# Bias rows of a three-layer conditioned stack moved from TensorE to GpSimd, ScalarE and the setup, with bias and scores in one ring

### What does this kernel compute?

```python
h = gelu(x @ Wi[e] + bi[e]);  o = h @ Wo[e] + bo[e]                 # bo: a row for each expert
out = gelu(x @ w1 + b1) @ w2 + b2                                   # branch 0, 1; branch 2 has three layers
x = _ln(src) * (1.0 + scale) + shift
q, k, v = x @ Wq + bq, x @ Wk + bk, x @ Wv + bv                     # 16 heads of 16
scores = q @ k.T / sqrt(16) + attention_bias;  scores = where(mask, -inf, scores)
ctx = softmax(scores) @ v
x = x + (ctx @ Wo + bo)
h = _ln(x) * g2 + beta2
ff = gelu2(h @ W1 + b1) @ W2 + b2                                   # gelu2(x) = x * sigmoid(1.702 x)
return x + ff
```

### What was edited?

TensorE's bias products go. GpSimd adds the expert's bo, the branch's last bias, bo and b2 to the rows that the residual sum will use (`biased`). ScalarE writes the MLP's first bias into the PSUM bank (`seed`), on which the hidden product then adds up. In the setup g2 is multiplied into W1, beta2 @ W1 is added to b1, and bv @ Wo to bo. ScalarE makes the mask instead of VectorE. `bias_ring` has seven buffers, the sum of scores and bias is written back into it, and `x_scores` goes; a bias buffer comes free when its scores have been transposed. The orders of the streams on all engines are others.

```diff
 ORDER = {
-    "PE": "gfhghhrghhghhfghhghhhhgghhghhrrhhhfhhhfrfrhhrfhhfhrhhrhhhrhhrrhhfrhfhh",
-    "ACT": "rhrrhrrhffhrhgfhgrhghhgrhhghhfhhfhfrhfhrhh",
+    "PE": "hhfhhfhhhhfrrhhfrhfhhhghhghhrhhghhhhhhgrgrhhgghhrgghhrfhhhhfrrhhfr",
+    "ACT": "rhrhrfhrrhfrrrhfrhfrfhhfhrfrhfhhrhghhghhhgrhghg",
...
-SKIP = {"PE": (2, 56, 27), "ACT": (4, 33, 28), "DVE": (5, 31, 32), "POOL": (0, 0, 2), "SP": (3, 20, 3)}
+SKIP = {"PE": (9, 101, 37), "ACT": (13, 56, 55), "DVE": (12, 53, 47), "POOL": (4, 0, 6), "SP": (10, 42, 4)}
...
-        NBIAS, NX, NPROBS = 4, 4, 5
+        NBIAS, NPROBS = 7, 5
         bias_ring = sb("bias_ring", [P, NBIAS, 2, S])
-        x_scores = sb("x_scores", [P, NX, 2, S])
...
             def load_bias(u):
                 if u >= NBIAS:
-                    e.wait_ge(sem["max_made"], 2 * (u - NBIAS) + 2)
+                    e.wait_ge(sem["turned"], u - NBIAS + 1)
...
-            def open_bank(n, sel):
-
-                mm(pD[:, n, :, :], sel.to_broadcast([P, P]), bias_rows[:, :].unsqueeze(1).to_broadcast([P, T, H]), start=True)
...
+                for k in range(K):
+                    mm(pD[:, TAIL, 0, :], col("L3_cond_bv", k).to_broadcast([P, P]),
+                       staged_weight(W_AT["Wo"] + k * H)[:, 0:H], k == 0)
+                for j in range(M):
+                    for k in range(K):
+                        last = mm(pD[:, TAIL, 1, j:j + 1], staged_weight(W_AT["W1"] + k * FF + j * P)[:, 0:P],
+                                  col("L3_cond_beta2", k), stop=True)
+                last.then_inc(sem["pe_folded"], 1)
...
-                    open_bank(SUM_F, select[:, 0, b:b + 1])
...
-                open_bank(SUM_F, select[:, 1, b:b + 1])
...
-                open_bank(BANK["v"], v_sel)
...
-                open_bank(SUM_T, o_sel)
...
                 def hidden(m2):
-                    if m2 == 0:
-                        e.wait_ge(sem["x3_hi"], b + 1)
-                    else:
-                        e.wait_ge(sem["gated"], 4 * b + m2)
-                    for n in range(2):
-                        mm(pD[:, TAIL, n, :], bias_rows[:, n * P:(n + 1) * P],
-                           hid_sel[:, m2:m2 + 1].to_broadcast([P, S]), start=n == 0)
-                    to_turned(TAIL, "W1", FF, 2 * P * m2, xc_parts, (sem["x3_lo"], b + 1), start=False).then_inc(sem["w1"], 1)
+                    e.wait_ge(sem["x3_lo"], b + 1)
+                    e.wait_ge(sem["hid_seeded"], 4 * b + m2 + 1)
+                    to_turned(TAIL, "W1", FF, 2 * P * m2, xc_parts, start=False).then_inc(sem["w1"], 1)
...
-                    if m2 == 0:
-                        open_bank(SUM_T, ff_sel)
...
+                act(flat(mask_add[:, b % 2, :, :]), flat(mask_u8[:, :, :]), ACT.Copy, scale=MASKED).then_inc(sem["mask_made"], 1)
...
-                affine_T(TAIL, gated[:, 0, :, :], [col("L3_cond_g2", k) for k in range(K)],
-                         [col("L3_cond_beta2", k) for k in range(K)], xc_hi, "x3", b)
-                yield
+                act(flat(xc_hi[:, :, :]), flat(pD[:, TAIL, :, :]), ACT.Copy).then_inc(sem["x3_hi"], 1)
+                yield
+
+                def seed(m2):
+
+                    if m2 == 0:
+                        e.wait_ge(sem["x3_lo"], b + 1)
+                    else:
+                        e.wait_ge(sem["gated"], 4 * b + m2)
...
+                    act(pD[:, TAIL, :, :], cols[:, col_at["L3_cond_b1"] + 2 * m2:col_at["L3_cond_b1"] + 2 * m2 + 2]
+                        .unsqueeze(2).to_broadcast([P, 2, S]), ACT.Copy).then_inc(sem["hid_seeded"], 1)
...
                     for t in range(T):
                         e.tensor_tensor_reduce(
-                            x_scores[:, xn, t, :], pS[:, t, :], bias_ring[:, n, t, :], 1.0, -3.4e38,
-                            ALU.add, ALU.max, row_max[:, xn, t:t + 1]).then_inc(sem["max_made"], 1)
+                            bias_ring[:, n, t, :], pS[:, t, :], bias_ring[:, n, t, :], 1.0, -3.4e38,
+                            ALU.add, ALU.max, row_max[:, n, t:t + 1]).then_inc(sem["max_made"], 1)
...
+            def biased(rows, bias, name):
+                e.tensor_tensor(rows[:, :, :], rows[:, :, :], bias.unsqueeze(1).to_broadcast([P, T, H]), ALU.add).then_inc(sem[name], 1)
+
             def wide(b):
+                e.wait_ge(sem["x0_turned"], b + 1)
+                e.wait_ge(sem["dma_norm1"], 16 * (b + 1))
+                biased(x_nat, norm1[:, 2, :], "x0_biased")
+                yield
                 root("wide", b, 1e-12)
                 yield
 
             def front(b):
+                e.wait_ge(sem["y1_turned"], b + 1)
+                e.wait_ge(sem["dma_brow"], 16 * (b + 1))
+                biased(y_nat, branch_row[:, :], "y1_biased")
+                yield
                 for i in range(2):
                     root("front", 2 * b + i, 1e-5)
                     yield
+                e.wait_ge(sem["x2_turned"], b + 1)
...
+                biased(res[:, b % 3, :, :], o_row[:, :], "x2_biased")
+                yield
...
             def tail(b):
                 root("tail", b, 1e-5)
+                yield
+                e.wait_ge(sem["ffn_in_made"], b + 1)
+                e.wait_ge(sem["dma_bcast"], 64)
+                biased(res[:, b % 3, :, :], ff_row[:, :], "x3_biased")
                 yield
```

More of the change, by code:

```diff
@@ L54 @@
 SEMAPHORES = (
[L56 to L67, removed]
+    "dma_angles", "dma_ints", "dma_consts", "dma_idx", "dma_cols", "dma_bcast", "dma_ada", "dma_b_ada", "dma_mod",
+    "dve_set", "dve_angles", "act_sine", "act_emb", "dve_rot", "dve_cols",
+    "pe_mod", "dve_mod", "pe_folded", "dve_folded", "dve_zeros", "dve_eye", "pool_set", "pool_ident",
+    "dma_w0", "dma_w1", "dma_w2", "dma_w3", "dma_w4", "act_w", "dve_w",
+    "dma_x", "dma_chosen", "dma_norm1", "dma_norm3", "dma_brow", "dma_mask", "dma_out", "dma_spill", "dma_raw0", "dma_raw1", "dma_raw2", "dma_raw3", "dma_stack0",
+    "dma_stack1", *(f"dma_bias{n}" for n in range(7)),
[3 rows of a table added]
+    "v_made", "mask_made",
     "scored", "max_made", "subtracted", "turned", "exp_made", "valued", "ctx_copied", "ctx_turned", "rden_made", "ctx_made",
-    "dve_tail", "dve_xo", "ctxT", "ctx_hi", "ctx_lo", "wo", "ffn_in_made", "ffn_turned", "x3_aff", "x3_hi", "x3_lo",
-    "w1", "tanh", "gated", "ffn_hi", "ffn_lo", "w2", "out_made",
+    "dve_tail", "dve_xo", "ctxT", "ctx_hi", "ctx_lo", "wo", "ffn_in_made", "ffn_turned", "x3_biased", "x3_hi", "x3_lo",
+    "hid_seeded", "w1", "tanh", "gated", "ffn_hi", "ffn_lo", "w2", "out_made",
     "wide_var", "wide_eps", "wide_rstd", "front_var", "front_eps", "front_rstd", "tail_var", "tail_eps", "tail_rstd")
@@ L150, in conditioned_stack @@
         ffn_in = sb("ffn_in", [P, T, H])
-        norm1 = sb("norm1", [P, 2, H])
+        norm1 = sb("norm1", [P, 3, H])
+        branch_row = sb("branch_row", [P, H])
+        o_row = sb("o_row", [P, H])
+        ff_row = sb("ff_row", [P, H])
         norm3 = sb("norm3", [P, 2, H])
@@ L165, in conditioned_stack @@
         cols = sb("cols", [P, NCOL])
[L166 to L175, removed]
         idx = sb("idx", [1, 3, NB], I32)
@@ L206, in slots @@
         def slots(tile):
-            return [flat(tile[:, 2 * n:2 * n + 2, :, :].rearrange("p a b c -> p a (b c)")) for n in range(2)]
-        staging = [*slots(x_scores), *slots(probs), *slots(bias_ring)]
+            return [flat(tile[:, n:n + 2, :, :].rearrange("p a b c -> p a (b c)")) for n in range(0, tile.shape[1] - 1, 2)]
+        staging = [*slots(probs), *(slots(bias_ring)[n] for n in (2, 0, 1))]
         NSTAGE = len(staging)
-        R_BRANCH, R_O, R_FF, R_V, R_HID = E, E + 3, E + 4, E + 5, E + 6
         def col(name, n=0):
@@ L218, in conditioned_stack @@
         NPIECE = -(-NW // PIECE)
-        SCALED = ((0, W_AT["Wq"], 1.0), (W_AT["Wq"], W_AT["Wk"], SCORE_SCALE), (W_AT["Wk"], W_AT["W2"], 1.0), (W_AT["W2"], NW, 0.5))
+        SCALED = ((0, W_AT["Wq"], 1.0), (W_AT["Wq"], W_AT["Wk"], SCORE_SCALE), (W_AT["Wk"], W_AT["W1"], 1.0),
+                  *((W_AT["W1"] + k * FF, W_AT["W1"] + (k + 1) * FF, col("L3_cond_g2", k)) for k in range(K)),
+                  (W_AT["W2"], NW, 0.5))
         def runs(i):
@@ L228, in runs_before, with staged_weight @@
             return sum(1 for i in range(NPIECE) for a0, _, _ in runs(i) if a0 < at)
+        W1_FIRST, W1_LAST = W_AT["Wo"] // PIECE, (W_AT["W2"] - 1) // PIECE
+        def staged_weight(at):
+            return staging[stage(at // PIECE)][:, at % PIECE:]
         def staged(i, a0, a1):
@@ L270, in sync_program @@
             load(as_int, a["ints"].partition_broadcast(P), "dma_ints")
-            load(consts[:, :], a["consts"], "dma_consts")
+            load(freq[:, :], a["freq"], "dma_consts")
             load(idx[0:1, :, :].rearrange("a b c -> a (b c)"), a["ints"].rearrange("(a b) -> a b", a=1), "dma_idx")
@@ L304, in load_norm3, with load_branch_row @@
                 load(flat(norm3[:, :, :]), mod_rows[b].partition_broadcast(P), "dma_norm3")
```

(104 more changed lines are left out.)

90 lines of the change are left out of this document (34 added, 56 removed), and 3 rows, old and new, of the table SEMAPHORES.

### What did one profiled run look like?

How to read it: one execution, slowest core, us unless ns; L and a number is a source line. 1 busy time by engine, 2 the same in 40 slices (tenths; PEclk the granted TensorE clock), 3 DMA queues, 4 the chain that set the end, 5 groups by cost and what they waited for, 6 DMA issues and landing times.

```text
span 2234.7 us, 43515 instructions
## 1 busy us (share of the span) xinstructions
PE 2019.8 (90%) x14515; PEld 1734.1 (78%) x14735; DVE 1564.3 (70%) x5410; ACT 1315.6 (59%) x2086; POOL 123.0 (6%) x268
## 2 busy tenths in 40 slices
PE   4689999999999999999999999999999999999986
PEld 3578778887877888777888777878777788778765
DVE  5466777777777677777766777767777767777764
ACT  3356566665656666566666665666656566565532
POOL 1000000000000000000000000000000000000000
PEclk8789999999999999999999999999999999999988
DMA  6355545545455455555445455545555545554440
GB/s 231 93 169 154 170 151 174 147 158 178 148 162 162 127 173 167 168 157 166 148 152 167 149 167 172 154 147 180 160 169 167 167 136 164 176 162 148 121 139 22
DMA packets 217606, 347.52 MB, mean 156 GB/s; under 512 B 29139, under 2 KB 115443, under 8 KB 217364
## 3 DMA queue, kind: packets, MB, share of 16 engines
q1 hardware_dynamic: 217364, 344.37, 50.3%
HBM read 285.51 MB, written 58.79 MB: 154 GB/s over the span
## 4 chain that ended last, share of the span: by engine, by line
PE 62%; DVE 12%; DMA 8%; issue 6%; SPq 6%; ACT 5%; DVEq 0%; POOL 0%; ACTq 0%; POOLq 0%
PE pD L426 41%; DMA out<-res 8%; PE pX L641 8%; PE pS L426 7%; SPq L267 5%; DVE x_scores L1132 3%; PE pC L426 3%; ACT gelu_out L738 2%; PE pD L431 2%; DVE x_scores L918 2%; DVE res L921 2%; ACT hid L738 1%; PE pC L661 1%; DVE res L915 1%; DVE xc_lo L915 1%
## 5 line engine op out<-in xcount | busy, mean ns | idle before, releaser
L1132 DVE CUSTOM_DVE_ANT_0 x_scores<-pS,bias_ring 128x256 f32<-128x256 f32 x1024 | 391.1, 420 | 222.2 <-PE pS L426 208.1
L738 ACT ACT_TABLE_LOAD x347 | 445.2, 1283 | 34.7 <-PE pD L426 28.0
L738 ACT ACTIVATE probs<-pX 128x512 f32<-128x512 f32 x512 | 305.1, 596 | 258.3 <-PE pX L641 253.4
L641 PE MATMUL pX<-ident,x_scores 128*128 128x128 f32 x2048 | 325.2, 282 | 60.3 <-DVE x_scores L918 58.4
L641 PEld LDWEIGHTS pX<-ident,x_scores 128*128 128x128 f32 x2048 | 235.8, 143 | 130.3 <-DVE x_scores L918 98.8
L918 DVE TENSOR_SCALAR x_scores<-x_scores,row_max 128x256 f32<-128x256 f32 x1024 | 315.7, 351 | 18.3
L426 PE MATMUL pS<-k_stack,q_stack 96*128 96x256 f32 x1024 | 305.8, 381 | 0.0
L426 PE MATMUL pD<-x,raw 128*128 128x256 f32 x1024 | 243.8, 381 | 3.6 <-ACT gelu_out L738 2.9
L426 PE MATMUL pD<-raw,gelu_out 128*128 128x256 f32 x1024 | 241.6, 379 | 0.0
L426 PEld LDWEIGHTS pS<-k_stack,q_stack 96*128 96x128 f32 x1024 | 199.5, 195 | 23.4
L426 PEld LDWEIGHTS pD<-raw,gelu_out 128*128 128x128 f32 x1024 | 189.9, 190 | 23.5
(11 more groups left out here) (152 smaller groups left out, 3676.3 us busy)
## 6 DMA issues: line engine op xcount, KB each, us to landing
bias_ring<-in_fside SPq DMA_DIRECT2D x512, 256.0 KB, 3.0
raw<-in_experts SPq DMA_DIRECT2D x128, 512.0 KB, 6.6
q_spill<-hid SPq DMA_DIRECT2D x96, 256.0 KB, 3.4
k_spill<-hid SPq DMA_DIRECT2D x96, 256.0 KB, 3.3
q_stack<-q_spill SPq DMA_DIRECT2D x128, 192.0 KB, 3.2
k_stack<-k_spill SPq DMA_DIRECT2D x64, 384.0 KB, 5.3
x_nat<-in_x SPq DMA_DIRECT2D x32, 256.0 KB, 7.7
norm<-in_expert_rows SPq DMA_DIRECT2D x32, 256.0 KB, 7.6
```

The source lines that it names most:

```text
L641: last = e.transpose(pX[:, k, t * P:(t + 1) * P], x_scores[:, u % NX, t, k * P:(k + 1) * P], ident[:, :])
L738: return e.activation(o, i, func, bias=bias, scale=scale)
L1132: e.tensor_tensor_reduce(x_scores[:, xn, t, :], pS[:, t, :], bias_ring[:, n, t, :], 1.0, -3.4e38, ALU.add, ALU.max, row_max[:, xn, t:t + 1 ...
```

### How long did it take before?

| | before |
|---|---|
| median of 3 runs | 2240.01 us (2234.26 to 2244.13) |
| the profiled execution's own time | 2236.58 us |
| its span in the trace | 2234.7 us |
| TensorE matmuls busy | 2019.8 us (90%) |
| TensorE weight loads busy (they overlap the matmuls) | 1734.1 us (78%) |
| VectorE busy | 1564.3 us (70%) |
| ScalarE busy | 1315.6 us (59%) |
| GpSimd busy | 123.0 us (6%) |
| mean granted clock of TensorE, as a share of full speed | 0.979 |

### Did it help?

Faster: a run takes 3.6% less time than it did.

| | before | after |
|---|---|---|
| median | 2241.28 us (4 runs, 2234.26 to 2244.13) | 2160.07 us (4 runs, 2158.48 to 2163.10) |
| ratio to before, 95% interval | | 0.9644, 0.9618 to 0.9669 |
| span in the trace | 2234.7 us | 2159.0 us |

The change saves 81 us, 3.6%. The forecast of 2145 us was 15 us too low; the measured time lies in its range of 2095 to 2205 us.

The account below looks back on a forecast made before the run. The prediction took TensorE's matmuls, 93.6% busy between 190 and 2000 us, to set the pace. It summed 2240 - 126 + 19 + 15 = 2148 us and predicted 2145 us, range 2095 to 2205.

Parts of the forecast that it names:

- the bias products: TensorE's matmuls for hidden layer, bo, b2, bv, expert's and branch's bias: taking them off saves 126 us of matmul time.
- ScalarE's copies: Copies into PSUM ahead of hidden products, 597 ns each: 32 stops each grow by one copy, adding 19 us.
- a longer start: Pipeline fill: streams staggered by about one round more, adding 15 us.
- the new order's own gain: Order of the streams: no gain entered in the sum, only the longer fill's cost of 15 us.
- GpSimd's additions: Four additions a batch item on GpSimd, where their rows wait for a long product anyway: counted at nothing.
- less work on TensorE shortens the time one for one: Between 190 and 2000 us TensorE, 93.6% busy, sets the pace, so 126 us less matmul time comes off in full.
- The 32 stops at the gate: TensorE's stops at VectorE's gate, 16.5 us before: each grows by one ScalarE copy, 19 us together.
- The slow case: All 128 copies waited for, each behind a 1283 ns table load: adds 241 us, ends at 2355; slower had chance 0.08.

### Why the prediction came out near, and which of its steps were wrong

The forecast was 2145 us and the time 2160.07, but much of that nearness is luck. The forecast took 126 us off for the bias products, put 19 us on for ScalarE's copies and 15 for a longer start, and counted the new order's own gain and GpSimd's additions at nothing. The largest of these terms were wrong and partly cancelled. The main cause of the saving is that the bias products left TensorE in an arrangement (order of the streams, buffers, setup) in which the time that they free does not return as waits; neither part does it alone. With the products taken out of the kernel before and nothing else changed, the time fell by 21 us. With the whole change made but products of the same shapes, which add nothing, put back on TensorE, it fell by 23 us. With both it fell by 81 us: in the new arrangement the products are worth 57 us, in the old one 17 to 21.

**The bias products were counted at 126 us of TensorE's time; they are worth 57.** The forecast added the busy time of their groups: 58.8, 38.8 and 28.5 us. A matmul's busy time runs from its start to its modelled end, and the next matmul has started long before that. TensorE's timeline before shows a product of 512 columns that takes 0.40 us, with its successor 0.23 us later:

```profile
1003.44 0.40 PE L426 MATMUL pD<-bias_rows,select 128*128 128x512 f32 x1
1003.67 1.89 PE L426 MATMUL pD<-raw,gelu_out 128*128 128x256 f32 x8
```

and a pair of 256 columns that takes 0.47 us, with its successor 0.30 us later:

```profile
1068.84 0.47 PE L426 MATMUL pD<-sels,bias_rows 128*128 128x256 f32 x2
1069.14 0.28 PE L426 MATMUL pD<-xc_hi,w_hi 128*128 128x256 f32 x1
```

Put back into the new order as products that add nothing, they had 123.7 us in their own rows, raised TensorE's total busy time by 63.8 us and the time by 57.5 us. Taken out of the old order they lowered that total by 45.5 us. The distances from start to start add up to some 78 us in the trace of the kernel before, so even they are more than the total shows. The Trainium skill's page "Perfetto Trace Analysis", section "Tensor Engine Instruction (MATMUL, LD_WEIGHTS)", says of these ends that "the TE profile time is a model, not a measurement"; the two pairs of rows above, where a matmul starts inside its predecessor, fit with that, though they do not prove it: work that overlaps would look the same.

**That less work on TensorE shortens the time one for one.** The forecast took TensorE's busy share of 93.6% as a sign that its work alone sets the pace. With the products alone taken out of the kernel before, TensorE had 45.5 us less to do and the kernel took 2219.75 us, 21 less: about half returned as longer waits. In the new arrangement the step nearly holds, 57.5 us of time for 63.8 us of work.

**The new order was counted only as a cost; it also removes a long wait.** An item came every 65.76 us before and every 62.27 after, 108 us over 31 intervals. The products account for 57 of these, and GpSimd's additions and the copies took 27 back (below), so by subtraction some 78 us came from the rest: the order, the seven buffers, the mask on ScalarE and what moved into the setup. One part of it is isolated: before, the second norm of an item waited until the store of the item three back had landed (VectorE idle for 41.6 us ahead of it), and TensorE then waited for the norm, 48.6 us in 29 stops. With a fourth buffer, the order and the products as they were, the old kernel took 2189.48 us, 52 less. In the new order that wait of TensorE is absent. The wait stood in the trace of the kernel before, but the forecast weighed only the waits that the change names.

What the rest does beyond that wait is seen in whole times. With products back on TensorE the new kernel took 2217.60 us; less the 29 and 4 us that the additions and copies cost, that is an estimate of 2185 us, if they cost the same there, close to the 2189.48 of the old order with a fourth buffer; the longer start is included. So with the products in place the rest gave little beyond the freed wait. What it gave is that taking the products off then counted 57 us, and in the old order with a fourth buffer only 17. Which part of the rest does this was not tried apart. It fits that TensorE's waits for `xc_hi`, `hid` and the gate (results of ScalarE and VectorE) fell from 57 to 10 us; but other waits grew, and TensorE's idle time in the whole run was 215 us before and 212 after.

**GpSimd's additions were counted at nothing; they cost 29 us.** They are indeed nearly always done before anyone asks for their result: VectorE waits for one of them 4.5 us in the whole run. But they slow VectorE. Without them the kernel takes 2131.16 us instead of 2160.07. The timeline of the kernel after shows how, GpSimd first, then VectorE:

```profile
1022.31 1.43 POOL L1235 TENSOR_TENSOR x_nat<-x_nat,norm 128x512 f32<-128x512 f32 x1
```

```profile
1022.52 1.69 DVE L1041 TENSOR_SCALAR ffn_in<-res,tail_mean_var,tail_rstd 128x256 f32<-128x256 f32 x2
```

The addition runs to 1022.31 + 1.43 = 1023.74 us. Of the two operations the first lasted 1.37 us instead of 0.41 and ended at 1023.89, 0.15 us behind the addition; the second had its usual length. All 29 of these normalisations that began inside an addition, and 26 of the 27 subtractions of the row maximum that did (the other began in its last 60 ns), ended so, 0.15 us behind it. Their means grew from 409 to 839 ns and from 351 to 373 ns. Of 126 subtractions that were already under way when an addition began, 125 kept their length; additions that began beside such an operation took 1.43 us (median), the others 1.27. Not only operations on one tensor are hit: three that read two tensors from SBUF and began well inside an addition ended 0.28 us behind it. Operations that read PSUM kept their length beside an addition (the reading of the scores 418 ns, 420 before), and so did the norm's statistics, which read one tensor from SBUF. The subtraction is what TensorE's transposes wait for, and those waits went from 97.3 to 74.3 us when the additions were left out.

The Trainium skill's page "SBUF — State Buffer", section "Who interferes with whom", says that VectorE's `tensor_scalar` can take a port pair shared with GpSimd and that the one that comes second is blocked for the whole of the other's instruction; the 55 operations above, which ended 0.15 us behind the addition, agree.

**The copy ahead of the hidden product was counted at 19 us; it costs about 4, if anything.** Leaving the 128 copies out gave 2156.17 us, and TensorE waited for them 5.4 us in all. The 32 stops at the gate, 16.5 us (which stand in the row of the hidden layer's bias products, not of ScalarE), did not grow by a copy each: they went, and without the copies there was one of 1.4 us. So the new arrangement ended these stops, copies or not. The slow case, in which all 128 copies are waited for, did not come: four were. Its 2355 us had also left out the 15 us of the longer start, with which it is 2370.

**The longer fill was counted at 15 us; by the clock it is 33, and what it costs lies below that.** The first item's tail came at 201.0 us instead of 170.9, and the end after the last tail grew by 2.5. But ahead of the first tail and behind the last TensorE idles only 10.7 us longer (65.6 to 76.4); in the rest it works, partly on the MLPs of experts that it did later before. So that the 15 us were too low is not shown. The first scores in PSUM are read at 124.8 instead of 92.9 us, before and after (the view by tile, first 300 us; first start is the first number behind the lengths):

```profile
L1132 DVE CUSTOM_DVE_ANT_0 x_scores<-pS,bias_ring x102: 393/420/427, 92.9 to 296.4; 128x256 f32<-128x256 f32 x102
```

```profile
L1142 DVE CUSTOM_DVE_ANT_0 bias_ring<-pS,bias_ring x88: 392/420/425, 124.8 to 296.2; 128x256 f32<-128x256 f32 x88
```

TensorE's timeline in the kernel after shows what stands ahead of them, the new setup products from 49.69 us, then nearly the whole expert MLP of the second item, and only then the transposes for the first item's q, k and v (`ident,res`), which before came at 58.10 us:

```profile
49.69 2.04 PE L441 MATMUL pD<-probs,cols 128*128 128x256 f32 x4 [2.48 <-DMA probs<-in_weights]
...
58.22 1.09 PE L441 MATMUL pD<-ident,x_nat 128*128 128x128 f32 x4
60.15 3.75 PE L441 MATMUL pD<-x,raw 128*128 128x256 f32 x8 [0.84 <-ACT x L746]
...
79.31 0.60 PE L441 MATMUL pD<-ident,res 128*128 128x128 f32 x4
```

The setup products and their wait take 58.2 - 47.2 = 11 us, the second item's MLP some 20, which is work that only moved. This is read from the timeline; neither was taken out by itself.

The terms by the traces, between the first tail and the last: products -57, GpSimd's additions +25 (0.80 us an item), copies +2, and by subtraction -78 for the rest; the start and the end +33. Together that is -75, as the two traces differ. Each term was taken out of the new kernel by itself, and the products show that a term can have another size in another order.

### What carries over to other kernels?

Do not price TensorE products by their group's busy time (126 us here). The distance from start to start (78 us) is nearer, but a run that leaves them out and the engine's total in it (45 to 64 us) decide. Before counting work taken off a busy engine as time saved, add up that engine's stops, ask what ends each (here a store three items back), and whether they would only grow; one more buffer may be worth more than the work (52 us against 21 here), and work taken off may count only after a change of order. Work moved to GpSimd is not free for VectorE even when its result comes in time: look for VectorE's `tensor_scalar` on SBUF, and its operations on two tensors in SBUF, that will begin inside it.

### What was not expected of the hardware?

A GpSimd addition of 128x512 took 1.28 to 1.43 us in the means of its four groups. A VectorE operation on SBUF of 0.41 us that began inside one ended 0.15 us behind it, after up to 1.37 us, while one that had begun before it kept its length. The same store of 256 KB landed 7.9 us after its issue in the order before and 4.4 us after it in the order after (medians); in the timeline before, three expert loads are issued right ahead of it. That these loads make the difference was not tested.
